# First layer of a two-layer vision tower: channel-major embedding from split operands, split key/value products, softmax on scores in PSUM, residual and norm in PSUM

### What is the reference?

```python
# embedding: 16x16 patches of 3 channels, 768 values each
patches = lax.conv_general_dilated(pixel_values, conv_w, window_strides=(PATCH, PATCH), padding='VALID', ...)
h = (patches + conv_b) as [32, 25, 192] + pos_emb
# attention of layer 0: H = 8 heads of 24 channels, 2 groups of queries
q = (x @ Wq).reshape(b, 1, n, G, HD).transpose(0, 3, 1, 2, 4)
kv = (x @ Wkv).reshape(b, n, 2, G, HG, HD).transpose(2, 0, 3, 4, 1, 5)
k = kv[0] * SCALE
v = kv[1]
attn = jnp.einsum('bghnd,bghne->bghde', k, v)      # 24 x 24 for each image and head
attn = jax.nn.softmax(attn, axis=-1)
out = jnp.einsum('bghde,bgne->bghnd', attn, q)
out = out.transpose(0, 2, 1, 3, 4).reshape(b, n, c) @ Wproj + bproj
h = _layernorm(h + out)
# then: top-2 of 8 experts with layernorm; differential attention with layernorm; adapter attention with layernorm
```

### Which lines change?

Chunks of pixels and convolution weights, the embedded tokens and the key/value weights are each cut into a high part (type fp32r, written by a ScalarE copy) and a low part (the difference, by VectorE or GpSimd); a product is the sum of fp32r matmuls high by high, low by high and high by low. The embedding is now computed channel-major (weights stationary, 400 token columns at a time), the low parts of the last 64 channels sharing partitions with their high parts; positions and bias are added by VectorE, and no transposes follow. Ten matmuls run ahead of the first chunk. A group's key/value product is five fp32r matmuls of 384 columns. Keys by values is one 25x32 by 25x24 product per image and head (256 in all), all 8 groups side by side in banks 0 to 3, and the softmax reads them there. The reordering copies are half as many and twice as wide. The residual enters PSUM by matmuls with the identity, and the layernorm reads its sums there. The diff, cut to its core:

```diff
-KV = 2 * 128 + C
+KV = 2 * C
+WC = 256
...
+        def round_of(r):
+            return view(ps[:, 0, 96 * r:96 * r + 1], [[512, IG], [D0, 4], [1, D0]])
...
         def reorder(h, half):
             pairs = []
-            for a in range(2):
-                first = (2 * h + a) * N
-                for r in range(4):
-                    n0 = (r - first) % 4
-                    count = len(range(n0, N, 4))
-                    src = ps[32 * h:32 * h + 32, O0_BANK[half], a * N + n0:a * N + n0 + 1]
-                    at = 2 * HALF * half + (first + n0) // 4
-                    dst = o0[32 * r:32 * r + 32, at:at + 1]
-                    pairs.append((view(dst, [[16 * N, 2], [2 * N, B // 4], [1, count]]),
-                                  view(src, [[512, 2], [2 * N, B // 4], [4, count]])))
+            for rr in range(4):
+                n0 = (rr - 2 * h * N) % 4
+                count = len(range(n0, 2 * N, 4))
+                src = ps[32 * h:32 * h + D0, O0_BANK[half], n0:n0 + 1]
+                at = 2 * HALF * half + (2 * h * N + n0) // 4
+                dst = o0[32 * rr:32 * rr + D0, at:at + 1]
+                pairs.append((view(dst, [[16 * N, 2], [2 * N, B // 4], [1, count]]),
+                              view(src, [[512, 2], [2 * N, B // 4], [4, count]])))
             return pairs
...
+            pool.wait_ge(wkv_high, 3)
+            pool.tensor_tensor(wkv_lo[:, 0, :], wkv0a, wkv_hi[:, 0, :].bitcast(F32), ALU.subtract).then_inc(wkv_low, 1)
...
+            def low_first(n):
+                pool.wait_ge(x0_done, 2 * n + 2)
+                pool.wait_ge(x0_high, 2 * n + 2)
+                pool.tensor_tensor(slotted(x0_tail[CB:128], n), dense_half(xpb[0:CB], n), slotted(x0_tail[0:CB], n).bitcast(F32), ALU.subtract).then_inc(x0_low, 1)
+                pool.wait_ge(x0_low, 2 * n + 1)
+                pool.tensor_tensor(slotted(x0_lo, n), dense_half(xpa, n), slotted(x0_hi, n).bitcast(F32), ALU.subtract).then_inc(x0_low, 1)
+                pool.wait_ge(x0_low, 2 * n + 2)
+            low_first(0)
+            low_first(1)
...
+            fill(xpa[:, :], 0.0, vbd_zero)
+            fill(xpb[0:CB, :], 0.0, vbd_zero)
...
-                pe.wait_ge(patch_in[k], 16)
-                for t in range(TT):
-                    pe.matmul(tok_bank(0, t), pat[:, k, 128 * t:128 * t + rows(t)], pat[:, k, T:],
-                              start=(k == 0 and t % 2 == 0), stop=False, skip_group_check=True)
-            pe.wait_ge(const_in, 32)
-            for t in range(TT):
-                pe.matmul(tok_bank(0, t), sel[:, 128 * t:128 * t + rows(t)], posb,
-                          start=False, stop=True, skip_group_check=True).then_inc(conv_done, 1)
-            to_channels(0, 4, range(TT))
-            pe.wait_ge(w0_in, 32)
-            pe.wait_ge(pool_set, PREP)
-            for g in range(G):
...
-                if g >= 4:
-                    pe.wait_ge([kv_act, kv_dve][g % 2], (g - 4) // 2 + 1)
-                pe.matmul(ps[:, g % 4, 0:KV], padded(xpa, g), wkv0a[:, :], start=True, stop=False)
-                pe.matmul(ps[:, g % 4, 0:KV], padded(xpb[0:CB], g), wkv0b[:, :], start=False, stop=True).then_inc(kv_ready, 1)
-            for n in range(2):
-                out = ps[:, 4 + n, 0:HALF]
-                pe.matmul(out, wq0a, images(xpa, n), start=True, stop=False)
-                pe.matmul(out, wq0b, images(xpb[0:CB], n), start=False, stop=True).then_inc(q0_ready, 1)
+                hi, lo = pat_hi[:, k % 2, :], pat_lo[:, k % 2, :]
+                first, final = k == 0, k == KCH - 1
+                for n in range(2):
+                    tok = slice(WC + HALF * n, WC + HALF * n + HALF)
+                    pe.wait_ge(pat_high, 3 * k + n + 2)
+                    pe.matmul(ps[:, n, 0:HALF], hi[:, 0:CA], hi[:, tok], start=first, stop=False)
+                pe.wait_ge(pat_low, 4 * k + 2)
+                for n in range(2):
+                    tok = slice(WC + HALF * n, WC + HALF * n + HALF)
+                    pe.matmul(ps[:, n, 0:HALF], lo[:, 0:CA], hi[:, tok], start=False, stop=False)
+                    pe.matmul(ps[:, 2 + n, 0:HALF], hi[:, CA:WC], hi[:, tok], start=first, stop=False)
+                for n in range(2):
+                    tok = slice(CA + HALF * n, CA + HALF * n + HALF)
+                    pe.wait_ge(pat_low, 4 * k + n + 3)
+                    pe.matmul(ps[:, n, 0:HALF], hi[:, 0:CA], lo[:, tok], start=False, stop=final)
+                    mm = pe.matmul(ps[:, 2 + n, 0:HALF], hi[:, CA:WC], lo[:, tok], start=False, stop=final)
+                    if final:
+                        mm.then_inc(conv_done, 1)
+                    elif n:
+                        mm.then_inc(chunk_done, 1)
...
+            def queries(n):
+                tok = slice(HALF * n, HALF * n + HALF)
+                pe.wait_ge(x0_done, 2 * n + 2)
+                pe.matmul(ps[:, 6 + n, 0:HALF], wq0a, xpa[:, tok], start=True, stop=False)
+                pe.matmul(ps[:, 6 + n, 0:HALF], wq0b, xpb[0:CB + 1, tok], start=False, stop=True).then_inc(q0_ready, 1)
+            def keys_values(g):
+                out = ps[:, 4 + g % 2, 0:KV]
+                if g == 0:
+                    pe.wait_ge(wkv_low, 3)
+                if g % 4 == 0:
+                    pe.wait_ge(x0_high, g // 2 + 2)
+                if g >= 2:
+                    pe.wait_ge([kv_act, kv_dve][g % 2], g // 2)
+                pe.matmul(out, padded(x0_hi, g), wkv_hi[:, 0, :], start=True, stop=False)
+                pe.matmul(out, padded(x0_hi, g), wkv_lo[:, 0, :], start=False, stop=False)
+                if g % 4 == 0:
+                    pe.wait_ge(x0_low, g // 2 + 2)
+                pe.matmul(out, padded(x0_tail, g), wkv_hi[:, 1, :], start=False, stop=False)
+                pe.matmul(out, padded(x0_tail, g), wkv_lo[:, 1, :], start=False, stop=False)
+                pe.matmul(out, padded(x0_lo, g), wkv_hi[:, 0, :], start=False, stop=True).then_inc(kv_ready, 1)
+            def keys_by_values(g):
+                pe.wait_ge([kv_act, kv_dve][g % 2], g // 2 + 1)
+                if g and g % 2 == 0:
+                    pe.wait_ge(s0_shifted, g // 2)
+                for a in range(2):
+                    for h in range(HG0):
+                        for i in range(IG):
+                            tok = slice(32 * i, 32 * i + N)
+                            mm = pe.matmul(ps[32 * h:32 * h + 32, i, 48 * g + D0 * a:48 * g + D0 * a + D0],
+                                           kv0[tok, g, HG0 * a + h, :], kv0[tok, g, H0 + HG0 * a + h, 0:D0], start=True, stop=True)
+                mm.then_inc(s0_ready, 1)
...
-            def keys_by_values(r):
...
-                for gg in range(2):
-                    g = 2 * r + gg
-                    for a in range(2):
-                        mm = pe.matmul(ps[:, 2 * gg + a, 0:IG * CH], k0[:, g, 128 * a:128 * a + 128],
-                                       v0[:, g, :, CH * a:CH * a + CH], start=True, stop=True)
-                mm.then_inc(s0_ready, 1)
...
+            def residual(t):
+                n, cols = rows(t), slice(128 * t, 128 * t + rows(t))
+                out = tok_bank(2, t)
+                pe.matmul(out[:, 0:CA], xpa[:, cols], ident, start=(t % 2 == 0), stop=False, skip_group_check=True)
+                pe.matmul(out[:, CA:C], xpb[0:CB + 1, cols], ident[0:CB + 1, 0:CB], start=False, stop=False, skip_group_check=True)
+            def project0(t):
                 n = rows(t)
                 for s in range(2):
-                    pe.matmul(tok_bank(2, t), view(o0[:, 256 * t + s:256 * t + s + 1], [[2, n]]), wp0[:, s, :], start=(s == 0), stop=False)
-                pe.matmul(tok_bank(2, t), xb[CB:CB + 1, 0:n], bp0, start=False, stop=True).then_inc(proj_ready, 1)
+                    mm = pe.matmul(tok_bank(2, t), view(o0[:, 256 * t + s:256 * t + s + 1], [[2, n]]), wp0[:, s, :],
+                                   start=False, stop=(s == 1), skip_group_check=True)
+                mm.then_inc(proj_ready, 1)
+            pe.wait_ge(w0_in, 32)
+            pe.wait_ge(pool_set, PREP)
+            queries(0)
+            for g in range(4):
+                keys_values(g)
+            keys_by_values(0)
+            keys_by_values(1)
+            queries(1)
+            keys_values(4)
+            keys_values(5)
+            keys_by_values(2)
+            keys_by_values(3)
+            keys_values(6)
+            keys_values(7)
+            keys_by_values(4)
+            keys_by_values(5)
+            pe.wait_ge(const_in, 16)
+            turn_a0(0)
+            turn_a0(1)
+            by_queries(0)
+            by_queries(1)
+            keys_by_values(6)
+            keys_by_values(7)
+            turn_a0(2)
+            pe.wait_ge(s0_shifted, 4)
+            for t in range(4):
+                residual(t)
+            by_queries(2)
+            keep_busy(5, 4)
+            turn_a0(3)
+            by_queries(3)
+            pe.wait_ge(a0T_done, 4)
```

(203 more changed lines are left out.)

183 lines of the change are left out of this document (55 added, 128 removed).

### Where does the old version spend its time?

One profiled execution on the slowest core, in us unless ns is written; L12 is line 12 of the kernel. 1 busy time (PEld: TensorE's weight loads), 2 busy tenths in 40 slices (PEclk: granted clock), 3 DMA queues, 4 the chain that ended last, 5 costly groups with the idle time before them and its releaser, 6 DMA issues.

```text
span 359.5 us, 6471 instructions
## 1 busy us (share of the span) xinstructions
PE 314.3 (87%) x2572; PEld 250.3 (70%) x2572; DVE 159.1 (44%) x478; ACT 99.0 (28%) x241; POOL 107.8 (30%) x165
## 2 busy tenths in 40 slices
PE   5999978599797999999999994787498888999992
PEld 4772335487557999999999973676366675757781
DVE  0023458757571212110111107475747766463765
ACT  1023334651301110111111110357433310473330
POOL 9300000003714428334443231381802320042402
PEclk9989999889989999999999998599969999999997
DMA  7999500001002676889998314000000000000002
GB/s 269 301 275 282 141 0 0 4 0 45 25 0 57 206 271 208 283 296 300 290 286 282 129 40 132 1 2 0 2 2 3 2 2 0 0 3 2 3 2 68
DMA packets 11927, 37.84 MB, mean 105 GB/s; under 512 B 1783, under 2 KB 5751, under 8 KB 11666
## 3 DMA queue, kind: packets, MB, share of 16 engines
q1 hardware_dynamic: 9978, 33.50, 29.9%
q0 software_dynamic: 1920, 3.93, 3.7%
HBM read 34.23 MB, written 3.19 MB: 104 GB/s over the span
## 4 chain that ended last, share of the span: by engine, by line
PE 69%; issue 9%; DVE 8%; POOL 6%; DMA 5%; ACT 2%; SPq 0%; POOLq 0%
PE ps L768 10%; PE ps L756 7%; PE ps L755 7%; PE ps L573 5%; PE ps L598 5%; PE ps L798 4%; PE ps L833 3%; PE ps L639 3%; PE ps L947 2%; DMA xs<-x_rows,from_row 2%; PE ps L615 2%; PE ps L616 2%; POOL v_bd L534 2%; PE ps L679 2%; PE ps L653 2%
## 5 line engine op out<-in xcount | busy, mean ns | idle before, releaser
L755 PE MATMUL ps<-xga,w1t 128*128 128x128 f32 x240 | 46.4, 274 | 0.0
L756 PE MATMUL ps<-xgb,w1u 65*128 65x128 f32 x240 | 46.4, 274 | 0.0
L464 POOL TENSOR_TENSOR rstd<-veps,neg_half 128x2 f32<-128x2 f32 (+1 forms) x16 | 10.6, 660 | 107.9 <-DVE veps L1352 107.9
L1463 DVE COPY ys<-ps 128x192 f32<-128x192 f32 x20 | 7.2, 358 | 79.7 <-PE ps L768 79.7
L768 PE MATMUL ps<-w1t,hid 128*128 128x192 f32 x240 | 42.2, 326 | 0.0
L1091 ACT ACTIVATE hid<-ps 128x768 f32<-128x768 f32 x20 | 16.2, 810 | 92.4 <-PE ps L756 92.4
L768 PEld LDWEIGHTS ps<-w1t,hid 128*128 128x128 f32 x240 | 38.6, 190 | 0.0
L495 POOL DMA_INDIRECT y_rows<-ys,to_row x20 | 19.8, 988 | 57.9 <-DVE ys L1463 57.6
L755 PEld LDWEIGHTS ps<-xga,w1t 128*128 128x128 f32 x240 | 36.3, 191 | 0.0
L756 PEld LDWEIGHTS ps<-xgb,w1u 65*128 65x128 f32 x240 | 36.3, 191 | 0.0
L534 POOL COPY v_bd<-v_f 32x192 f32<-32x192 f32 x64 | 22.5, 351 | 37.4 <-ACT v_f L1017 33.7
(11 more groups left out here) (222 smaller groups left out, 570.4 us busy)
## 6 DMA issues: line engine op xcount, KB each, us to landing
w1t<-in_wt SPq DMA_DIRECT2D x20, 960.0 KB, 5.4
w1u<-in_wu SPq DMA_DIRECT2D x20, 240.0 KB, 6.3
pat<-in_pat SPq DMA_DIRECT2D x6, 496.0 KB, 6.9
w1a<-in_w1a SPq DMA_DIRECT2D x1, 1322.0 KB
y<-y_rows SPq DMA_DIRECT2D x6, 192.0 KB, 3.4
w1b<-in_w1b SPq DMA_DIRECT2D x1, 835.2 KB
x_rows<-x_tok SPq DMA_DIRECT2D x3, 192.0 KB, 2.0
out<-x_tok SPq DMA_DIRECT2D x6, 96.0 KB, 1.7
```

The source lines that it names most:

```text
L755: pe.matmul(out, w1t[:, b, 128 * k:128 * k + 128], xga[:, j % 2, :], start=True, stop=False)
L756: mm = pe.matmul(out, w1u[0:CB + 1, b, 128 * k:128 * k + 128], xgb[:, j % 2, :], start=False, stop=True)
```

### How fast was the old version?

| | before |
|---|---|
| time, median | 361.71 us |
| time of the profiled execution | 361.27 us |
| its span | 359.5 us |
| mean granted TensorE clock | 0.951 |
| TensorE matmuls busy | 314.3 us (87%) |
| VectorE busy | 159.1 us (44%) |
| ScalarE busy | 99.0 us (28%) |
| GpSimd busy | 107.8 us (30%) |
| DMA | 37.84 MB, mean 105 GB/s |

### What was predicted before the run?

TensorE was taken to bound the kernel up to the end of the first layer. Gains of 5 + 7.5 - 6 + 11 + 3, about 20 us, gave 341 us as likeliest, 8 times in 10 between 333 and 350.

### What happened to the run time?

Run time went down by 4.6%.

The changed kernel takes 344.82 us (median of 4 executions, 343.18 to 347.68) against 361.61 us; the ratio is 0.9536, 95% interval 0.9468 to 0.9605. It is faster by 16.8 us. In this document an execution over 1.5% above the quickest of its kernel counts as slow; ratios are formed without such executions, medians with all of them.

A forecast was written before the change was run, and what follows sets the result against it.

The forecast's parts named there:

- Embedding done with split products by 17 us: First layer's embedding: 60 fp32r matmuls take 11 us, it ends near 17 us, key/value work starts near 21; gain 5 us.
- Keys and values, five cheap products a group for two dear ones: First layer's key/value products: a group takes 0.95 us instead of 1.9; gain 7 to 8 us over 8 groups.
- Small products for the scores: Keys by values: 11 us become 512 small instructions at 0.025 to 0.05 us, 13 to 25 us; loss 2 to 14.
- No copies between rounds, wider reordering copies and a shorter tail: First round of scores to projection, 31.4 us, some 20 outside these products: 10 to 12 us given back.
- Projection and layernorm without bias and addition on the path: End of the first layer: no addition and no bias matmul on the path; gain 2 to 4 us.
- What follows keeps its length: Behind the first layer: the rest needs its output and keeps its length, so savings come off the end one for one.

### Why was the prediction right in total and wrong in two of its steps?

The prediction was 341 us, between 333 and 350; measured were 344.82. Its frame held: the first layer is bound by TensorE and what is saved there reaches the end almost one for one. The first gather of the expert stage comes 18.8 us earlier, the end of the span 16.8. Two of its terms were far off, in opposite directions.

**Main cause.** The kernel is faster because TensorE has less to do in the first layer: up to the end of the gate logits it is busy 63.3 us in place of 80.8, and they end 18.8 us earlier. The largest single part that was tested is the split operands. An fp32r product of 400 columns costs 0.18 us where a float32 one costs 0.88, so three or five of them are cheaper than one or two. This was measured in a variant that starts streaming the expert weights later and so has no stalls: it took 335.3 us, and 350.2 us with all products of embedding and keys/values put back to plain float32. That is 14.9 of the 26.3 us by which the variant leads the kernel before; by its quickest execution (344.6 us) it is 9.2, and by the traces, at the start of the projection, 11.0. With the copies of the scores out of PSUM put back alone, the variant took 341.0 us, 3 to 6 us more. In the change as made, with its stalls, the executions spread too far to show the same: plain float32 in the embedding alone gave 348.2 us, in keys/values alone 343.9. What is left was not tested on its own; in the traces it is the wider reordering copies (2.95 us a half in place of 4.27), the bias matmuls and the residual addition.

**Embedding done with split products by 17 us, a gain of 5 us forecast: right.** It ends on TensorE at 16.4 us, and the first group of keys and values goes through at 22.0 instead of 26.4, a gain of 4.4. The forecast let the chunks' arrival set the pace; in the trace TensorE sets it, as the 60 products fill the 11.4 us from 5.0 to 16.4 without a gap. Put back to float32, the embedding ended at 24.4 us. With keys and values in float32 too, their first group began at 26.7 us, against 26.4 in the kernel before, with half of the query products already done: the channel-major layout alone gains about 1 us.

**Keys and values, five cheap products a group for two dear ones, 7 to 8 us forecast: right mechanism, too large.** A group costs 0.87 us at the upper clock. But four of the eight groups ran largely at the lower clock and took 6.4 us together, so the eight take 9.9 us in place of 15.7, a gain of 5.8.

**Small products for the scores, a loss of 2 to 14 us forecast: the first step that failed.** It priced them at 0.025 to 0.05 us an instruction from the second layer's products with 64-column weights. They took 0.011 us: 128 matmul instructions in 1.43 us, 5.7 us for all 512 where the kernel before spent 11.3. The step also missed both prices that they do have. TensorE stood still twice, for 2.59 and 1.64 us: a round is 64 products, which are 128 matmul instructions and 256 with their weight loads, and is consumed in 1.4 us. And the granted clock was 0.50 behind them. Net of the stalls the step gained 1.4 us where the sum had a loss of 6. Putting off the weight streaming removed the stalls and brought 9.5 us (335.3 us). Replacing the small products by wide ones of nearly twice their TensorE time, on other data, removed stalls and low clock and brought nearly the same, 9.7 us (335.2 us). So the small products, chosen to save work, cost the change as made about 10 us against wide ones.

The Trainium skill, page "Runtime: NRT & Kernel Launch", section "Instruction fetch mechanics", states that instructions are refilled in blocks of 256 (16 KiB), that the next block is fetched while the current one runs, and that this fetch is hidden behind the pace of dispatch. The traces agree on the block: 24 packets of 16 KB for 6044 matmuls and weight loads after, 20 for 5144 before. The stalls of 1.6 to 2.6 us speak against the hiding where a block is consumed in 1.4 us, if they are waits for instructions, as their timing suggests; other rounds at the same rate passed without one.

**No copies between rounds, wider reordering copies and a shorter tail, 10 to 12 us forecast: the second step that failed.** Between the first round and the projection the kernel before spent 31.4 us, 20.1 of them outside the scores' products. The changed kernel spends 37.4 us there; without the small products (5.6), the stalls (4.2) and the products for queries, keys and values that now lie in between (9.4) it is 18.2, a gain of 1.9. The three gaps of 1.3 us between rounds are gone, and from the last round's end to the projection it is 11.7 us in place of 16.3. But the product with the queries for the first half of the images has moved ahead of the last round, where it takes 3.7 us at the lower clock, and TensorE waits 2.7 us before it, beside the third round. With wide products, and the clock at 1.00, the same remainder was 12.9 us, a gain of 7.2: more than half of what is missing went to the lower clock.

So the sum came near the truth by luck. The small products were put 7 us too dear and the copies and the tail 9 us too generous, and the two errors cancelled.

**Projection and layernorm without bias and addition on the path, 2 to 4 us forecast: somewhat more.** From the start of the projection to the end of the gate logits it is 11.7 us in place of 16.3, a gain of 4.6 us.

**"What follows keeps its length": nearly.** From the first gather to the end it takes 1.9 us longer. Of that, 1.7 us come before the wait for gathered rows behind the fourth expert block, and the granted clock in the stretch up to and through the first blocks is 0.92 and 0.96 where the kernel before had 1.00.

Open: why the second stall of the float32 embedding came with idle DMA engines, when the same spacing of rounds passed without one in other runs; and why the clock falls behind small products where it doesn't behind wide ones.

### What carries over to other kernels?

Count instructions per microsecond as well as columns: here bursts of 128 tiny matmuls were followed by stalls of up to 2.6 us, most of them under heavy DMA traffic, and by the lower clock, and cost about 10 us against wide ones. Where a gap inside a group of equal matmuls is put down to "issue" alone, look for the instruction packets of the DMA queues beside it, and try moving a large prefetch that isn't needed yet. Split fp32r products paid here (9 to 15 us) where TensorE bounds the stretch and the splits run on idle engines while data is still arriving. And check a forecast term by term: this one was near only because two errors cancelled.

### What did the runs show of the hardware?

- 64 float32 products of 25x32 by 25x24 (128 matmul instructions) on changing row groups, the 32-partition slices that hold the weights, took 1.43 us, 0.011 us a matmul instruction, against 0.048 for 128x64 weights with 25 columns. The Trainium skill, page "TensorE: Matmul & The Clock Gate", section "Part 3: Packing small matmuls", says that weight loads overlap running matmuls only where the row group differs; the two rates fit it, but no run here changed the row group alone.
- Each of the five stalls in the first layers of these runs ended 2.2 to 2.9 us after a 16 KB instruction packet had landed (26.4 to 29.15, 35.4 to 38.01, 44.8 to 47.18, 33.8 to 36.56, 32.4 to 35.28), whether the DMA engines were full or idle.
- Without any stall, the granted clock still fell from 1.00 to 0.50 after three rounds of small products and 1.4 us of idle time, and stayed there for 13 us in which TensorE was nearly always busy; with wide products and the same 1.4 us of idle time it stayed at 1.00.
